# Position attention's projections as three fp16 products over split operands

## The edit

The rows that go into a projection, and the weights, are kept as two fp16 tensors: a rounded one (`hi`) and the rest (`lo`). Each product becomes three passes, hi x hi, hi x lo and lo x hi, that accumulate in PSUM. The rows are split by GpSimd (two operations for each 128 x 512 tile, four tiles a batch), after ScalarE has copied the turned tile from PSUM to `turned32`; the weights are split once at the start, `hi` by ScalarE, `lo` by VectorE, each with a power of two as scale. The scales are undone where results are taken out. The uses of `misc` get a new order and new slots, and the semaphores of an earlier layer are freed.

```diff
+        xT_hi = sb("xT_hi", [P, 2, KD, S], F16)      (and xT_lo, oT_hi, oT_lo, w_in_hi, w_in_lo, w_out_hi, w_out_lo)
-        USES = {"qk2": (2, 4), "qk3": (6, 8), "v0": (10, 12), "xT0": (13,), "v1": (14, 16), "xT1": (17,), "qk0": (18, 20),
-                "oT0": (21,), "qk1": (22, 24), "oT1": (25,), "out0": (26, 28), "out1": (30, 31)}
+        USES = {"qk2": (0, 2), "qk3": (4, 6), "oT0": (7,), "v0": (10, 12), "xT0": (13,), "v1": (14, 16), "xT1": (17,),
+                "qk0": (18, 20), "oT1": (21,), "qk1": (22, 24), "out0": (26, 28), "out1": (30, 31)}
+        TURNS = ("oT0", "xT0", "xT1", "oT1")
...
@@ GpSimd
+                def split_rows(b, kind, use):
+                    n, k = turns_before(b, kind, use), int(use[2])
...
+                    pool.wait_ge(misc_free, uses_before(b, kind, use) + 1)
+                    pool.tensor_tensor(hi, turned32[:, k, :], zero[:, 0:1].broadcast_to([P, S]), ALU.add).then_inc(rows_split, 1)
+                    pool.wait_ge(rows_split, n * 2 + 1)
+                    pool.tensor_tensor(lo, turned32[:, k, :], hi, ALU.subtract).then_inc(rows_split, 1)
                 def batch(b, kind):
                     split(b, kind, 2)
                     if kind != "last":
                         rstd_of(b + 1)
                     split(b, kind, 3)
+                    if kind != "first":
+                        split_rows(b, kind, "oT0")
                     pool.wait_ge(xn_ready, b * 4 + 4)
                     pool.tensor_tensor(xres[...], xres[...], b_o[...], ALU.add).then_inc(preadded, 1)
                     if kind != "last":
-                        for i in range(2):
-                            split(b, kind, i)
+                        split_rows(b, kind, "xT0")
+                        split_rows(b, kind, "xT1")
+                        split(b, kind, 0)
+                    if kind != "first":
+                        split_rows(b, kind, "oT1")
+                    if kind != "last":
+                        split(b, kind, 1)
@@ ScalarE
                     act.wait_ge(misc_done, uses_before(b, kind, f"xT{k}") + 1)
-                    act.activation(xnT[:, batch_of(b, kind, 0) % 2, k, :], misc[:, :], ACT.Copy).then_inc(misc_free, 1)
+                    need(act, rows_split, 2 * turns_before(b, kind, f"xT{k}"))
+                    act.activation(turned32[:, k, :], misc[:, :], ACT.Copy).then_inc(misc_free, 1)
...
+                for w, hi, lo, at in W_PARTS:
+                    act.activation(hi, w, ACT.Copy, scale=split_scale[:, at:at + 1]).then_inc(w_hi_ready, 1)
@@ VectorE
-                            dve.tensor_tensor(rows, rows, misc[...], ALU.add).then_inc(misc_free, 1)
+                            dve.scalar_tensor_tensor(rows, misc[...], out_take[:, 0:1], rows,
+                                                     ALU.mult, ALU.add).then_inc(misc_free, 1)
...
-                for side in range(2):
-                    dve.tensor_reduce(top[:, side:side + 1], w_in[:, :, side * D:(side + 1) * D], AX.XY, ALU.max, ...)
+                for part in range(3):
+                    dve.tensor_reduce(top[:, part:part + 1], w_in[:, :, part * D:(part + 1) * D], AX.XY, ALU.max, ...)
...
                 scales()
+                split_weights(0)
+                split_weights(1)
...
+                split_weights(2)
+                split_weights(3)
@@ TensorE
-                    ins = pe.matmul(misc[:, :], w_in[:, k, at:at + P], xnT[:, batch_of(b, kind, i) % 2, k, :], start=(k == 0),
-                                    stop=(k == KD - 1))
+                    if i < 2:
+                        pe.wait_ge(rows_split, 2 * turns_before(b, kind, f"xT{k}") + 2)
+                    at, par = (i % 2) * D + (i // 2) * P, batch_of(b, kind, i) % 2
+                    for n, (w, xT) in enumerate(((w_in_hi, xT_hi), (w_in_lo, xT_hi), (w_in_hi, xT_lo))):
+                        ins = pe.matmul(misc[:, :], w[:, k, at:at + P], xT[:, par, k, :], start=(k == 0 and n == 0),
+                                        stop=(k == KD - 1 and n == 2))
...
                     for k in range(KD):
-                        ins = pe.matmul(misc[:, i * D:(i + 1) * D], rowsT[:, k, (2 * j + i) * P:(2 * j + i + 1) * P],
-                                        w[:, k, :], start=(k == 0), stop=(k == KD - 1))
+                        for n, (hl, wl) in enumerate(((0, 0), (0, 1), (1, 0))):
+                            ins = pe.matmul(misc[:, i * D:(i + 1) * D], rows[hl][:, k, at], w[wl][:, k, :],
+                                            start=(k == 0 and n == 0), stop=(k == KD - 1 and n == 2))
...
+                            if i == 0:
+                                pe.wait_ge(rows_split, 2 * turns_before(b, kind, "oT1") + 2)
...
-                            pe.wait_ge(o_scaled, b * 4)
+                            pe.wait_ge(o_scaled, b * 4 - 2 + 2 * j)
...
                 turn_x(0, "start", 0)
                 turn_x(0, "start", 1)
+                pe.wait_ge(w_lo_ready, 2)
```

More of the change, by code:

```diff
@@ L304, in sb @@
             return ctx.enter_context(nc.sbuf_tensor(f"h_{name}", shape, dt))
+        sems = []
         def sem(name):
-            return ctx.enter_context(nc.semaphore(f"h_{name}"))
+            sems.append(nc.alloc_semaphore(name=f"h_{name}"))
+            return sems[-1]
         mix_ps = [ctx.enter_context(nc.psum_tensor(f"h_mix_ps{o}", [P, 512], F32)) for o in range(KD)]
@@ L528, in _ @@
                 pipelined(pe, slot)
+        C.mix_sems = sems
 def attend_weights(nc, C, ctx):
@@ L672, in unit @@
             return g - back, j - delay + back * NKV
+        nc.clear_and_free_semaphores(C.mix_sems)
         with nc.Block() as block:
@@ L939, in position_attention @@
         eye2 = sb("eye2", [P, 32], F16)
[L940 to L943, removed]
+        top = sb("top", [P, 8])
+        top_all = sb("top_all", [P, 8])
+        bound = sb("bound", [P, 8])
+        power = sb("power", [P, 8])
+        split_scale = sb("split_scale", [P, 5])
+        split_unscale = sb("split_unscale", [P, 5])
+        qk_take = sb("qk_take", [P, 2])
+        v_take = sb("v_take", [P, 1])
+        out_take = sb("out_take", [P, 1])
         qk_scale = sb("qk_scale", [P, 2])
@@ L957, in position_attention @@
         proj = xn[:, :, :].rearrange("p (s a) d -> p s (a d)", s=2)
-        xnT = sb("xnT", [P, 2, KD, S])
+        xT_hi = sb("xT_hi", [P, 2, KD, S], F16)
+        xT_lo = sb("xT_lo", [P, 2, KD, S], F16)
         v_sb = sb("v_sb", [P, QT, H * (HD + 1) + HD])
@@ L967, in position_attention @@
         o_tok = sb("o_tok", [P, QT, D])
-        oT = sb("oT", [P, KD, S])
+        turned32 = sb("turned32", [P, KD, S])
+        oT_hi = sb("oT_hi", [P, KD, S], F16)
+        oT_lo = sb("oT_lo", [P, KD, S], F16)
+        w_in_hi = sb("w_in_hi", [P, KD, 3 * D], F16)
+        w_in_lo = sb("w_in_lo", [P, KD, 3 * D], F16)
+        w_out_hi = sb("w_out_hi", [P, KD, D], F16)
+        w_out_lo = sb("w_out_lo", [P, KD, D], F16)
         tab_ready = sem("tab_ready")
@@ L1005, in position_attention @@
         preadded = sem("preadded")
+        w_hi_ready = sem("w_hi_ready")
+        w_lo_ready = sem("w_lo_ready")
+        rows_split = sem("rows_split")
         v_passed, p_passed = C.vector_passed, C.pool_passed
@@ L1008, in position_attention @@
         MAX_READ = 16 * 2
-        NSCALE = 9
-        USES = {"qk2": (2, 4), "qk3": (6, 8), "v0": (10, 12), "xT0": (13,), "v1": (14, 16), "xT1": (17,), "qk0": (18, 20),
-                "oT0": (21,), "qk1": (22, 24), "oT1": (25,), "out0": (26, 28), "out1": (30, 31)}
+        ROWS_SCALED, TAKES_SCALED, ALL_SCALED = 8, 17, 21
+        W_PARTS = ([(w_in[:, :, i * D:(i + 1) * D], w_in_hi[:, :, i * D:(i + 1) * D], w_in_lo[:, :, i * D:(i + 1) * D], 1 + i)
+                    for i in range(3)] + [(w_out[:, :, :], w_out_hi[:, :, :], w_out_lo[:, :, :], 4)])
+        USES = {"qk2": (0, 2), "qk3": (4, 6), "oT0": (7,), "v0": (10, 12), "xT0": (13,), "v1": (14, 16), "xT1": (17,),
+                "qk0": (18, 20), "oT1": (21,), "qk1": (22, 24), "out0": (26, 28), "out1": (30, 31)}
+        TURNS = ("oT0", "xT0", "xT1", "oT1")
         OF_LAST_BATCH = ("oT0", "oT1", "out0", "out1")
@@ L1031, in uses_before, with turns_before @@
             return base + names[kind].index(use)
+        def turns_before(b, kind, use):
+            base = {"start": 0, "first": 2, "mid": 4 * b, "last": 4 * b, "end": 4 * b - 2}[kind]
+            return base + [u for u in TURNS if u in names[kind]].index(use)
         def all_batches(eng, slot):
@@ L1168, in rstd_of @@
                     wait_alone(pool, mv_ready, b * 4 + 4, p_passed)
-                    pool.tensor_scalar(var_eps[:, :], mv[:, :, 1], EPS, None, ALU.add).then_inc(var_ready, 1)
+                    pool.tensor_scalar(var_eps[:, :], mv[:, :, 1], EPS, LN_SCALE ** -2, ALU.add,
+                                       ALU.mult).then_inc(var_ready, 1)
                     pool.wait_ge(var_ready, b + 1)
```

(85 more changed lines are left out.)

15 lines of the change are left out of this document (8 added, 7 removed).

## The program it belongs to

```python
def _L0_attn_b_ref(x, W_in, b_in, W_out, b_out, rel_emb):   # x: layernorm of the rows, 16 batches of 512 x 256
    qkv = x @ W_in + b_in                                   # W_in 256 x 768
    q, k, v = jnp.split(qkv, 3, axis=-1)                    # 16 heads of 16
    scores = jnp.einsum('bhqd,bhkd->bhqk', q, k) / 4.0
    attn = jax.nn.softmax(scores + bias, axis=-1)           # bias: gathered from rel_emb
    out = jnp.einsum('bhqk,bhkd->bhqd', attn, v)
    out = out.transpose(0, 2, 1, 3).reshape(b, s, e)
    return out @ W_out + b_out
```

## Where the time went without the edit

| What | Value |
|---|---|
| Median time | 2422.79 us |
| Profiled execution: its time, its span | 2421.44 us, 2419.6 us |
| Mean granted TensorE clock | 0.957 of full |
| TensorE, VectorE, ScalarE, GpSimd busy | 90%, 75%, 53%, 27% |
| From the first setup of position attention to its first score | 888.5 to 926.7 us |
| Clock granted from 880 to 940 us, and from 1000 to 1200 us | 0.63, 1.00 |
| Projections of q and k (L1445), 256 records | 146.1 us busy |
| Exponentials (L1240), 1024 | 646.9 us busy, 684 ns each |
| Score maxima (L1336), 1024 | 665.9 us busy, 688 ns each |
| GpSimd's fp16 cast of q or k (L1179), 64 | 67.7 us busy, 1058 ns each |

### Its profile

The page is one execution under the profiler, slowest core; times in us unless marked ns, Lnnn a source line. Parts: engine busy times, 40 slices in busy tenths (PEclk is TensorE's granted clock), DMA queues, the critical chain, the costliest instruction groups (busy, mean ns, idle before and its releaser), DMA issues. The chain is left out here.

```text
span 2419.6 us, 49543 instructions
## 1 busy us (share of the span) xinstructions
PE 2180.0 (90%) x15597; PEld 1006.4 (42%) x15597; DVE 1811.4 (75%) x5639; ACT 1280.8 (53%) x2635; POOL 644.7 (27%) x702
## 2 busy tenths in 40 slices
PE   5599899769999975999999999999999974999998
PEld 5588457534444431233333333333333332444443
DVE  6599346478888865877777777777777736888886
ACT  6556245223333322777777777777777752333333
POOL 3444112123443331222221112222211101433433
PEclk8799999879999986999999999999999996999999
DMA  7000000120000001111111111111111101000000
GB/s 216 1 0 0 1 1 1 58 81 0 0 0 0 0 2 45 46 46 43 41 42 40 43 45 46 45 42 40 39 46 41 46 2 37 26 17 26 17 26 27
DMA packets 87271, 77.35 MB, mean 32 GB/s; under 512 B 32574, under 2 KB 77470, under 8 KB 86446
## 3 DMA queue, kind: packets, MB, share of 16 engines
q1 hardware_dynamic: 87094, 75.13, 10.7%
HBM read 49.34 MB, written 25.73 MB: 31 GB/s over the span
## 5 line engine op out<-in xcount | busy, mean ns | idle before, releaser
L1336 DVE CUSTOM_DVE_ANT_0 b_biased<-b_s_ps,b_bias_tab 128x512 bf16<-128x512 f32 x1024 | 665.9, 688 | 210.7 <-PE b_s_ps L1468 189.6
L1240 ACT ACTIVATE b_probsT<-b_t_ps,b_s_unscale 128x512 f32<-128x512 f32 x1024 | 646.9, 684 | 242.8 <-PE b_t_ps L1488 236.8
L1766 ACT ACTIVATE part_f<-experts__f,gscaled_f 128x256 f32<-128x256 f32 x512 | 215.0, 471 | 427.5 <-PE experts__f L2017 427.5
L2017 PE MATMUL experts__f<-w_hi_f,xT_hi_f 128*128 128x512 f16 x1024 | 392.4, 383 | 0.0
L2017 PE MATMUL experts__f<-w_lo_f,xT_hi_f 128*128 128x512 f16 x1024 | 390.8, 382 | 0.0
L2017 PE MATMUL experts__f<-w_hi_f,xT_lo_f 128*128 128x512 f16 x1024 | 390.5, 381 | 0.0
L1505 PE MATMUL b_o_ps<-b_probsT,b_v_sb 128*32 128x512 f32 x2048 | 272.8, 604 | 16.0 <-DVE b_o_tok L1367 13.9
L1179 POOL TENSOR_TENSOR b_parts<-b_xn,b_zero 128x512 f16<-128x512 f32 x64 | 67.7, 1058 | 816.7 <-ACT b_xn L1224 658.4
L1721 POOL TENSOR_TENSOR pair_f<-part_f 128x512 f32<-128x512 f32 x128 | 166.6, 1302 | 440.4 <-ACT part_f L1766 440.4
L1879 DVE SCALAR_TENSOR_TENSOR acc_f<-experts__f,gscaled_f,acc_f 128x256 f32<-128x256 f32 x384 | 185.8, 484 | 74.2 <-PE experts__f L2017 61.4
L1468 PE MATMUL b_s_ps<-b_k_stacks,b_q_stacks 48*128 48x512 f16 x1024 | 202.6, 392 | 32.2 <-DMA b_k_stacks<-b_probsT 21.4
(11 more groups left out here) (217 smaller groups left out, 3294.3 us busy)
## 6 DMA issues: line engine op xcount, KB each, us to landing
b_q_stacks<-b_q_parts SPq DMA_DIRECT2D x384, 32.0 KB, 1.8
b_k_stacks<-b_k_parts SPq DMA_DIRECT2D x384, 32.0 KB, 1.8
xres<-in_x_dram SPq DMA_DIRECT2D x16, 512.0 KB, 4.4
b_q_parts<-b_parts SPq DMA_DIRECT2D x32, 256.0 KB, 2.0
b_k_parts<-b_parts SPq DMA_DIRECT2D x32, 256.0 KB, 2.0
out_dram<-xres SPq DMA_DIRECT2D x16, 512.0 KB, 2.9
b_bias_tab<-b_ext SPq DMA_DIRECT2D x1, 4352.0 KB, 12.6
w_f<-in_few_dram SPq DMA_DIRECT2D x2, 2048.0 KB
```

Source lines behind the costliest of these rows:

```text
L1240: act.activation(probsT[:, kt, 2 * hp + e, :], bank(t_ps, e, t)[:, :], ACT.Exp, scale=s_unscale[:, 0:1]).then_inc(exp_done, 1)
L1336: dve.tensor_tensor_reduce(out=biased[:, t % 2, e, :], in0=bank(s_ps, e, t)[:, :], in1=bias_tab[:, window * S:(window + 1) * S], scale=1.0 ...
L1766: act.activation(part[:, j % 2, e - 4, :], main[n][:, h * D:(h + 1) * D], ACT.Copy, scale=gscaled[:, par, j, e:e + 1]).then_inc(scalar_fre ...
L2017: ins = pe.matmul(main[n][:, :], xs[:, par, j, k, :], ws[:, k, n * 512:(n + 1) * 512], start=(m == 0), stop=(m == 3 * KD - 1))
```

## A guess before measuring

TensorE was taken to bound position attention. From 2422.8 us, 70 kept in the batches came off and 6 lost mainly in the opening were added, about 2358; the forecast was 2355 us, range 2325 to 2390.

## Measured

Change in run time: -1.3%.

The changed kernel takes 2391.45 us (median of four runs, 2389.6 to 2392.5) against 2422.66 us beside it: a ratio of 0.9871, with a 95% interval of 0.9854 to 0.9888. It is faster by 31 us, or 1.3%, which is clear of the noise; 68 us were forecast, and the time lies 1.5 us above the range.

A forecast was written before the change was run, and what follows sets the result against it.

The forecast's parts named there:

- TensorE bounds position attention, and cheaper products shorten it: Position attention: TensorE busy 193.7 of 200 us, VectorE 157.2, ScalarE 149.4; a batch takes about 64.9 us.
- A part falls from 1.06 to 0.66 us: Each of 16 projection parts a batch: three products at 0.22 us, saving 0.40 a part, 6.4 a batch, 102 in all.
- New waits of 2 us a batch: Position attention's batches: waits on VectorE, ScalarE and row splits take back 2 us, leaving 4.4 a batch, 70 in all.
- The opening loses 6 us: Before the first projection: maxima, weight splits and two row splits, plus one split at the end, cost 6 us.
- The strongest way to the other side: Single projection bank stalls each batch 7.1 us, 0.7 more than products save; about 2440 us with the opening; slower 0.05.

## Looking back

### Why the prediction was wrong: direction right, the part's price and the opening mis-sized

The main cause of the outcome: a part of a projection costs TensorE 0.76 us in place of 1.06, which with all 16 parts saves 4.6 us of its work in each of 16 batches. In the 14 full batches 2.6 us of that arrive, and the opening of position attention grew by 11.2 us. The miss of 36 us adds up so: the batches kept 40 us and not 70, the opening lost 5 us more than was forecast, the forecast of 2355 us lay 4 us below its own sum of 2359 with no reason given, and the layers around took 3 us less. The largest single loss inside the batches is a collision that the change's own GpSimd work makes: moved behind VectorE's row maxima, it gave back 15.9 us (2375.56 us against 2391.45).

1. **TensorE bounds position attention, and cheaper products shorten it.** Right for the kernel before and for this step. Compared with GpSimd out of the way in both, the new products are worth 3.17 us a batch: 64.36 us with the fp32 products in the new slots, 61.19 with the fp16 ones. But TensorE is then no longer the only limit: with one pass of three left out, 3.5 us more of its work went a batch, and only 0.8 us of time (1.1 in batches in which the clock held).

2. **A part falls from 1.06 to 0.66 us.** This step failed, and it is the largest error in the sum. The part takes 0.76 us. The forecast multiplied the step between two products (0.22 us) by three, while the time it was compared with, 1.06 us, ran up to the start of the next score. That last step takes 0.32 us behind a product of 512 columns, and 0.20 behind one of 256. A tenth of a microsecond over 256 parts is 25.6 us in the sum, of the 36 us by which the forecast missed. The right price alone would not have brought the time: with one pass left out a part took 0.54 us, less than was forecast, and the kernel still took 2378.18 us.

3. **New waits of 2 us a batch.** The size came out (4.6 us saved, 2.6 kept, so 2.0 lost), but by luck. It was set beside a saving of 6.4 us, and the waits grow with the saving: with one pass of three left out, 2.4 to 2.7 us of the further 3.5 did not arrive. The mechanism failed as well. The forecast suspected the path from the second row tile through ScalarE and two splits to its product. With GpSimd ordered behind the maxima, a batch took 61.19 us with the whole splits and 61.19 with the splits of all later batches cut to two columns, so GpSimd's work on that path costs a full batch nothing; ScalarE's copies stayed in both. About half of the loss, 1.07 us a batch, is another thing: GpSimd's cast of the first half of the attention's output runs when VectorE comes to the row maxima of slot 8. There an operation on 16 elements takes 0.91 us in place of 0.17, in every one of 12 batches, and TensorE waits for the result behind it. The Trainium skill, page "SBUF — State Buffer", section "SBUF: two separate sides", says that GpSimd shares one pair of ports with VectorE under an exclusive lock, for VectorE operations that run in a two-port performance mode or read two inputs from SBUF, and that whoever comes second waits for the other's whole instruction. The trace agrees with the lock: the held operation reads and writes SBUF and ends 0.03 us after GpSimd's. Which mode it ran in the trace does not show. Others keep their time beside GpSimd: those that read PSUM (0.42 us for the scaling of the output, with GpSimd or without), and also the transposition of the maxima (0.21) and the statistics of the rows (0.42), which have one input, in SBUF.

4. **The new order of the projection bank was not priced at all.** The forecast named the one bank as a queue and gave its new order no term. With the fp32 products kept, the new slots alone took 2443.95 us, 22 us more than the kernel before beside it, since GpSimd's addition of the output bias now met the same maxima (1.48 us). With that addition behind the maxima the same slots took 2412.58 us, 10 us less than the kernel before.

5. **The opening loses 6 us.** It lost 11.2. The forecast counted the new operations and not where they stand: the first rows' split came behind 6.9 us in which GpSimd, after its all-reduce and two memsets, shows no work, and so started 8.0 us after its rows were ready. Before, the same gap (6.82 us) stood ahead of a later split, and 2.0 us of it counted, since the first projections ran beside the rest. With that one split on VectorE the opening took 42.8 us and the kernel 2384.85. The Trainium skill, page "GPSIMD Engine Reference", section "Instruction dispatch", puts the first call of a newly loaded routine at about 6 us without a visible instruction; the gap of 6.9 us behind the all-reduce is near that size. What GpSimd does in it no run shows.

6. **The strongest way to the other side,** stalls of 7.1 us a batch from the single projection bank, did not come. The bank's waits are there, but small, and they did not grow: a projection of k in slot 22 finds TensorE idle for 0.6 us a batch until ScalarE has copied the half of the output that was turned in slot 21; before there were two such waits of 0.4 us, in slots 22 and 26.

What stays open: with GpSimd clear of the maxima, the new products still give 3.17 us a batch where 4.6 are saved. The run with two passes shows that slots without a part take up what slots with one give; which of VectorE and ScalarE holds them in each slot was not separated.

### What to carry to other kernels

Price a piece of TensorE's work from its start to the start of what follows, and the replacement in the same way, the last step included: an error of 0.1 us counts once per piece. Do not take the waits as fixed: what one engine saves, the others may keep; here a further 3.5 us a batch saved on TensorE gave 0.8. Where an engine off the critical path gets more work, or gets it earlier, look in the trace for a small operation of VectorE on SBUF that takes longer than its fellows while GpSimd runs, and order the two with a wait; here one wait was worth 16 us, half as much as the whole change. Before work is moved to GpSimd behind an all-reduce, look for a gap behind it: here the first split started 8.0 us after its input was ready.

### What the runs showed of the hardware that was not expected

The wait in slot 9 can cost more than itself. In three of the 14 full batches of the changed kernel the granted clock falls behind it; the stretch from 1384 us on is one of them. A row gives the stretch, its length, the busy us (instructions) of TensorE, its weight loads, VectorE, ScalarE and GpSimd, then the clock, the DMA share and GB/s:

```profile
1384.00:1386.00 2.00, 2.00 (x22) 1.01 (x22) 0.93 (x3) 2.00 (x4) 1.65 (x2) 1.00 0.00 0
1386.00:1388.00 2.00, 1.05 (x13) 0.26 (x12) 1.83 (x7) 1.70 (x5) 1.79 (x2) 1.00 0.04 8
1388.00:1390.00 2.00, 1.53 (x8) 0.23 (x8) 1.54 (x5) 0.65 (x2) 2.00 (x2) 0.62 0.04 4
1390.00:1392.00 2.00, 2.00 (x18) 0.38 (x15) 0.86 (x3) 0.01 (x1) 0.74 (x1) 0.53 0.46 152
```

TensorE was busy for 1.05 of 2 us, then the clock is 0.62 and 0.53 of full, near its lower level of 1.2 GHz, and back at 1.00 from 1392 us on. Those batches take 63.4 us where their neighbours take 61.9 to 62.1. With the old products in the new slots, where the wait was 2.03 us, seven of the 14 took 67.0 or 67.2 in place of 65.7 or 65.8. With two passes, where the wait was 1.21 us again, six took 62.0 to 62.6 in place of 60.8 to 61.0. With the wait cut to 0.48 us no batch did (60.9 to 61.4).

In the first batch the clock stays at 0.50 until 972 us, 36 us after the first score; before it rose at 954 us, 27 us after. That fits a first batch that is 0.8 us longer although its products are cheaper. The maxima of slot 8 fit it too: they take 1.93 us there in place of 0.17, beside GpSimd's addition of the output bias. No run isolates either.
